# MoE layer after a conditioned MoE, one core: FFN slot results added into the output rows by accumulating scatters instead of stored, gathered and combined

## What was changed

The output is filled with `x` early on by 32 copies from device memory to device memory. A slot's result gets its bias and is then multiplied, row by row, by the share of the token that stands in that row (`scaled`, four buffers). One indirect DMA of GpSimd for each slot then adds the 128 rows into their output rows (`compute_op=ALU.add`). Each of these scatters waits until the one before it has landed, since two slots can hold the same token. The routing tables become three times as wide, to yield the token and the share (in two parts) of each slot row; rows of padding get an index out of bounds. The slot buffers, the gathers of results, the combining steps and the stores of the output are gone.

```diff
+    R_WIDE = (R_EVEN[0], 3 * R_EVEN[1], 3 * R_EVEN[2])
+    PAD_AT = 1 << 20
...
-    LAST_DEAD = 2
+    FILL = -(-NT // (HALF - XB))
...
+        slot_out = [None] + [sb(f"slot_out{n}", [P, R_EVEN[n]], U32) for n in (1, 2)]
+        slot_share = [None] + [sb(f"slot_share{n}", [P, R_EVEN[n]], F32) for n in (1, 2)]
...
+            def fill_out(k):
+                for n in range(k * FILL, min((k + 1) * FILL, NT)):
+                    sp.dma_start(outf[n * P:(n + 1) * P, :], xf[n * P:(n + 1) * P, :]).then_inc(out_filled, 16)
...
+                    if b < KEPT // XB - 1:
+                        fill_out(b * XB + t)
...
-            def store_ffn(n, s, b):
-                sp.wait_ge(res_ready[n], s + 1)
-                sp.dma_start(ffn_out[n - 1][bass.ds(s * P, P), :], res[:, pair(n, b), :]).then_inc(res_stored[n][b % 2], 16)
...
-            def store_out(f, b):
-                sp.wait_ge(f_done, f + 1)
-                sp.dma_start(outf[bass.ds(f * P, P), :], fin_o[:, b, :]).then_inc(f_stored[b], 16)
...
+            for g in range(2 * NF - FD, 2 * NF):
+                sp.wait_ge(f_stored[g % FD], scattered(g, g % FD))
...
-            def gather_z(n, f, b, first=False, last=False):
-
-                if not first:
-                    pool.wait_ge(f_done, f - FD + 2)
-                pool.wait_ge(f_col_copied, f + 1)
-                if not last:
-                    copy_token_cols(n, f + 1 - R_FROM[n], (b + 1) % 4, f_col_copied)
-                for k in range(TOP):
-                    gather_by(token_col[:, b, k:k + 1], fin_z[:, b, k, :], ffn_out[n - 1], f_gathered[b])
...
-            for b in range(2):
-                pool.wait_ge(res_stored[2][b], all_turns(NF, b))
-            for j in range(HALF):
-                for k in range(TOP):
-                    gather_by(pos[2][:, k, j:j + 1], last_z[:, j, k, :], ffn_out[1], last_gathered[j])
...
+            def gather_ffn(g):
+
+                n, s = (1, g) if g < NF else (2, g - NF)
+                if s >= 3:
+                    pool.wait_ge(turned[n], s - 2)
+                elif n == 2:
+                    pool.wait_ge(turned[1], NF + s - 2)
+                gather_by(idx[n][:, s:s + 1], slot_rows[:, g % ROWS_RING, :], y_rows[n - 1], gathered[n][s % ROWS_RING])
+
+            def add_slot(g):
+
+                n, s = (1, g) if g < NF else (2, g - NF)
+                pool.wait_ge(res_ready[n], s + 1)
+                if g:
+                    pool.wait_ge(f_stored[(g - 1) % FD], scattered(g - 1, (g - 1) % FD))
+                nc.gpsimd.indirect_dma_start(
+                    out=outf, out_offset=bass.IndirectOffsetOnAxis(ap=slot_out[n][:, s:s + 1], axis=0),
+                    in_=scaled[:, g % FD, :], in_offset=None, bounds_check=T - 1, oob_is_err=False,
+                    compute_op=ALU.add).then_inc(f_stored[g % FD], 16)
+
+            for g in range(ROWS_RING):
+                gather_ffn(g)
+            pool.wait_ge(out_filled, 16 * NT)
+            for g in range(2 * NF):
+                if g + ROWS_RING == NF:
+                    pool.wait_ge(routed[2], 1)
+                    pool.wait_ge(o_stored, 16 * HALF)
+                if g + ROWS_RING < 2 * NF:
+                    gather_ffn(g + ROWS_RING)
+                add_slot(g)
...
+                if n == 1 and c == 0:
+                    for b in range(2):
+                        dve.wait_ge(c_stored[b], all_turns(HALF, b))
                 chunk_lo, chunk_hi = [P, CHUNK, P], [P, CHUNK, R_EVEN[n]]
                 tt(r.hot_lo[:, c % 2, :, :], lane[:, :].unsqueeze(1).to_broadcast(chunk_lo),
                    lo[:, pairs].unsqueeze(2).to_broadcast(chunk_lo), ALU.is_equal)
-                after(tt(r.hot_hi[:, c % 2, :, :], slot_tile[:, 0:R_EVEN[n]].unsqueeze(1).to_broadcast(chunk_hi),
+                hot_tile = r.hot_hi[:, c % 2, :, 0:R_EVEN[n]]
+                after(tt(hot_tile, slot_tile[:, 0:R_EVEN[n]].unsqueeze(1).to_broadcast(chunk_hi),
                          hi[:, pairs].unsqueeze(2).to_broadcast(chunk_hi), ALU.is_equal))
-                tt(r.hot_hi[:, c % 2, :, :], r.hot_hi[:, c % 2, :, :].bitcast(F32),
-                   token[:, first_tile:first_tile + CHUNK].unsqueeze(2).to_broadcast(chunk_hi),
+                for h in range(2 if n else 0):
+                    part = r.share_hl[:, h, :, :].rearrange("p k j -> p (k j)").bitcast(F32)
+                    ins = tt(r.hot_hi[:, c % 2, :, (1 + h) * R_EVEN[n]:(2 + h) * R_EVEN[n]], hot_tile.bitcast(F32),
+                             part[:, pairs].unsqueeze(2).to_broadcast(chunk_hi), ALU.mult)
+                if n:
+                    after(ins)
+                value = r.token_1 if n else token
+                tt(hot_tile, hot_tile.bitcast(F32),
+                   value[:, first_tile:first_tile + CHUNK].unsqueeze(2).to_broadcast(chunk_hi),
...
+                        after(copy(r.share_hl[:, 0, :, :], share[n][:, :, :]))
+                        tt(r.share_hl[:, 1, :, :], share[n][:, :, :], r.share_hl[:, 0, :, :].bitcast(F32), ALU.subtract)
+                        after(ts(r.token_1[:, :], token[:, 0:tiles], 1.0, None, ALU.add))
...
-                    copy(idx[n][:, :], rt[n].idx_sum[:, :]).then_inc(routed[n], 1)
+                    if n == 0:
+                        copy(idx[n][:, :], rt[n].idx_sum[:, :]).then_inc(routed[n], 1)
+                    else:
+
+                        wide = R_EVEN[n]
+                        found = r.idx_sum[:, 0:wide]
+                        tt(slot_share[n][:, :], r.idx_sum[:, wide:2 * wide], r.idx_sum[:, 2 * wide:3 * wide], ALU.add)
+                        after(ts(r.spread[:, :], found, 0.0, float(PAD_AT), ALU.is_equal, ALU.mult))
+                        after(tt(r.spread[:, :], r.spread[:, :], found, ALU.add))
+                        after(ts(slot_out[n][:, :], r.spread[:, :], float(R_FROM[n] * P - 1), None, ALU.add))
+                        ts(idx[n][:, :], found, 1.0, 0.0, ALU.subtract, ALU.max).then_inc(routed[n], 1)
...
+                place = ring(n, b)
                 dve.wait_ge(out_done[n], s + 1)
                 if not first:
-                    dve.wait_ge(res_stored[n][b % 2], turns(s - 2, b % 2))
-                elif n == 2:
-                    last = NF + s - 2
-                    dve.wait_ge(res_stored[1][last % 2], turns(last, last % 2))
-                tt(res[:, pair(n, b), :], ps_o[pair(n, b)], bias[:, bass.ds(e, 1), :].rearrange("p a n -> p (a n)"),
-                   ALU.add).then_inc(res_ready[n], 1)
+                    dve.wait_ge(f_stored[place], scattered((n - 1) * NF + s - FD, place))
+                row = scaled[:, place, :]
+                tt(row, ps_o[pair(n, b)], bias[:, bass.ds(e, 1), :].rearrange("p a n -> p (a n)"),
+                   ALU.add).then_inc(biased[n], 1)
+                dve.wait_ge(biased[n], s + 1)
+                ts(row, row, slot_share[n][:, bass.ds(s, 1)], None, ALU.mult).then_inc(res_ready[n], 1)
...
-            def output(n, f, b, first=False):
-                j = f - R_FROM[n]
-                dve.wait_ge(f_x_loaded[b], F_X_BEFORE + turns(f, b, FD))
...
-                stt(out=fin_o[:, b, :], in0=fin_z[:, b, 0, :], scalar=share[n][:, 0, bass.ds(j, 1)],
-                    in1=x_rows, op0=ALU.mult, op1=ALU.add).then_inc(f_half, 1)
-                dve.wait_ge(f_half, f + 1)
-                stt(out=fin_o[:, b, :], in0=fin_z[:, b, 1, :], scalar=share[n][:, 1, bass.ds(j, 1)],
-                    in1=fin_o[:, b, :], op0=ALU.mult, op1=ALU.add).then_inc(f_done, 1)
...
+            for s in range(ROWS_RING):
+                ffn_step(2, s, s)
+            tail = NF - 1 - (NF - 1) % ROWS_RING
+            run(dve, lambda s, b: ffn_step(2, s, b), ROWS_RING, tail, ROWS_RING)
...
-            for j in range(HALF):
-                k = j * LAST_LOADS // HALF
-                dve.wait_ge(f_x_loaded[k % FD], last_x_count(k))
-                dve.wait_ge(last_gathered[j], last_before[j] + 16 * TOP)
-                stt(out=last_z[:, j, 0, :], in0=last_z[:, j, 0, :], scalar=share[2][:, 0, j:j + 1],
-                    in1=last_x[:, j, :], op0=ALU.mult, op1=ALU.add).then_inc(f_half, 1)
-                dve.wait_ge(f_half, HALF + j + 1)
-                stt(out=last_x[:, j, :], in0=last_z[:, j, 1, :], scalar=share[2][:, 1, j:j + 1],
-                    in1=last_z[:, j, 0, :], op0=ALU.mult, op1=ALU.add).then_inc(f_done, 1)
```

More of the change, by code:

```diff
@@ L93, in moe_kernel @@
     cond_out = nc.dram_tensor("cond_slots", (R_SLOTS[0] * P, D), F32).ap()
-    ffn_out = [nc.dram_tensor(f"ffn_slots{n}", (R_SLOTS[n] * P, D), F32).ap() for n in (1, 2)]
     p_rows = nc.dram_tensor("p_rows", (T // 2, D), F32).ap()
@@ L177, in moe_kernel @@
         until(nc.sbuf_usable_end)
+        at(leak_end)
+        slot_out = [None] + [sb(f"slot_out{n}", [P, R_EVEN[n]], U32) for n in (1, 2)]
+        slot_share = [None] + [sb(f"slot_share{n}", [P, R_EVEN[n]], F32) for n in (1, 2)]
+        until(hid_T_at)
         at(leak_at)
@@ L230, in moe_kernel @@
```

(125 more changed lines are left out.)

## The computation

```python
def _L0_ffn_ref(inputs, Wg, We, be):
    logits = jnp.einsum('bsd,ed->bse', inputs, Wg)
    topw, sel = jax.lax.top_k(logits, K)
    topw = jax.nn.softmax(topw.astype(jnp.float32), axis=-1).astype(inputs.dtype)
    cw = jnp.sum(jax.nn.one_hot(sel, E, dtype=topw.dtype) * topw[..., None], axis=-2)
    y = jnp.einsum('bsd,eod->bseo', inputs, We) + be
    return jnp.einsum('bseo,bse->bso', y, cw)
...
x = x + _L0_ffn_ref(_L0_cond_ref(x, cond_64, ...), ...)
```

## Baseline

| | before |
|---|---|
| time, median of 3 (us) | 1094.99 (1094.51 to 1097.07) |
| the profiled execution's own time (us) | 1097.7 |
| its span (us) | 1096.0 |
| TensorE matmul busy | 1002.8 us, 92% |
| VectorE busy | 615.8 us, 56% |
| GpSimd busy | 339.2 us, 31% |
| mean granted TensorE clock | 0.961 |
| moved by DMA | 225.10 MB, mean 205 GB/s |

### Its profile

The page is one execution under the profiler, slowest core; times in us unless marked ns, Lnnn a source line. Parts: engine busy times, 40 slices in busy tenths (PEclk is TensorE's granted clock), DMA queues, the critical chain, the costliest instruction groups (busy, mean ns, idle before and its releaser), DMA issues.

```text
span 1096.0 us, 18373 instructions
## 1 busy us (share of the span) xinstructions
PE 1002.8 (92%) x4720; PEld 772.7 (71%) x4721; DVE 615.8 (56%) x1001; ACT 311.4 (28%) x588; POOL 339.2 (31%) x458
## 2 busy tenths in 40 slices
PE   7999999598999999999989999999899999999900
PEld 6778888365666666666658888887787887888700
DVE  5766653554555555555465555766565644666444
ACT  4412224232333333333342223333311111111100
POOL 0000022423233323000046431122333335767165
PEclk9999999699999999999999999999899999999955
DMA  8711246778878787433469773454654457999797
GB/s 309 254 52 39 77 160 225 256 245 268 252 242 252 235 255 230 141 115 113 134 195 302 234 259 108 138 154 125 219 162 146 150 167 246 321 325 310 262 301 237
DMA packets 144871, 225.10 MB, mean 205 GB/s; under 512 B 15272, under 2 KB 76200, under 8 KB 144696
## 3 DMA queue, kind: packets, MB, share of 16 engines
q1 hardware_dynamic: 114928, 127.44, 34.5%
q0 software_dynamic: 27824, 93.34, 27.9%
q10 hardware_dynamic: 2072, 3.71, 1.0%
HBM read 145.79 MB, written 78.64 MB: 205 GB/s over the span
## 4 chain that ended last, share of the span: by engine, by line
PE 84%; DMA 4%; POOL 4%; DVE 3%; issue 3%; ACT 1%; SPq 0%; ACTq 0%; POOLq 0%; DVEq 0%
PE ps_gu L1064 32%; PE ps_o L1064 22%; PE ps_o L1161 11%; POOL last_z L823 3%; PE ps_gu L979 2%; PE ps_hT L979 2%; PE ps_xT L979 2%; PE ps_o L1112 2%; PE ps_yT L979 2%; PE ps_o L1011 1%; DMA rows<-x_slots 1%; PE ps_r L1201 1%; PE ps_r L1039 1%; PE ps_yT L1201 1%; PE ps_yT L1112 1%
## 5 line engine op out<-in xcount | busy, mean ns | idle before, releaser
L1064 PE MATMUL ps_gu<-gu_w,rows_T 128*128 x852 | 243.8, 436 | 12.3 <-DVE rows_T L1839 8.5
L1064 PE MATMUL ps_o<-ffn_w,rows_T 128*128 x936 | 238.9, 404 | 2.1 <-DVE rows_T L1839 1.7
L1064 PEld LDWEIGHTS ps_gu<-gu_w,rows_T 128*128 128x128 f32 x852 | 165.0, 194 | 80.0 <-issue 46.0
L1064 PEld LDWEIGHTS ps_o<-ffn_w,rows_T 128*128 128x128 f32 x936 | 171.8, 190 | 39.2 <-issue 3.4
L823 POOL DMA_INDIRECT gather_ring<-in_x,idx x71 | 74.1, 1044 | 288.4 <-DMA x_slots<-gather_ring 170.8
L1161 PE MATMUL ps_o<-down_w,hid_T 128*128 x284 | 133.8, 593 | 1.1 <-ACT hid_T L1376 0.6
L1839 DVE TENSOR_TENSOR rows_T<-ps_xT,rows_T 128x512 fp32r<-128x512 f32 x126 | 86.9, 689 | 77.4 <-ACT rows_T L1376 77.1
L1376 ACT ACTIVATE rows_T<-ps_xT 128x512 fp32r<-128x512 f32 x126 | 76.0, 603 | 119.2 <-PE ps_xT L979 104.8
L2024 DVE TENSOR_TENSOR res<-ps_o,bias 128x512 f32<-128x512 f32 x78 | 53.9, 691 | 91.8 <-PE ps_o L1064 77.3
L1064 PE MATMUL ps_gu<-sh_w,rows_T 128*128 128x512 f32 x384 | 98.7, 404 | 1.2 <-ACT rows_T L1376 0.7
L1064 PE MATMUL ps_gu<-x_T,sh_w 128*128 128x512 f32 x384 | 92.8, 396 | 0.0
(11 more groups left out here) (189 smaller groups left out, 1296.0 us busy)
## 6 DMA issues: line engine op xcount, KB each, us to landing
ffn_slots<-res SPq DMA_DIRECT2D x78, 256.0 KB, 2.9
rows<-x_slots SPq DMA_DIRECT2D x284, 64.0 KB
cond_slots<-res SPq DMA_DIRECT2D x71, 256.0 KB, 2.9
x_slots<-gather_ring POOLq DMA_DIRECT2D x35, 512.0 KB, 5.4
we_raw<-in_L_ffn_We SPq DMA_DIRECT2D x32, 256.0 KB, 4.2
x_in<-in_x SPq DMA_DIRECT2D x7, 1024.0 KB, 7.5
gu_raw<-in_L_cond_w_gate SPq DMA_DIRECT2D x8, 512.0 KB, 3.8
gu_raw<-in_L_cond_w_up SPq DMA_DIRECT2D x8, 512.0 KB, 5.3
```

The costliest lines, as they stand in the source:

```text
L1064: ins = pe.matmul(dst, lhs(l, c), rhs(r, c), start=n == 0, stop=n == len(steps) - 1)
```

## On the chip

The edit cost 10.7% of the run time.

| | before | after |
|---|---|---|
| time, median (us) | 1095.15 (1094.51 to 1097.07) | 1211.33 (1209.58 to 1216.87) |
| span of the profiled execution (us) | 1096.0 | 1208.5 |
| TensorE matmul busy (us) | 1002.8 | 1058.2 |
| GpSimd busy (us) | 339.2 | 375.5 |
| moved by DMA (MB) | 225.10 | 196.26 |

The change makes the kernel slower: the ratio after to before is 1.1066, with a 95% interval of 1.1027 to 1.1106. The medians are of four runs each. First the page after.

A forecast was written before the change was run, and what follows sets the result against it. The prediction took the serial chain of accumulating scatters, each waiting until the one before had landed, to bound the FFN stage: 792 + 78 x 4.75 = 1162 us, range 1085 to 1235.

The forecast's parts named there:

- The tail goes, and nothing else of the change costs time: After the last FFN slot: the 55 us of store, gathers and combining vanish; output fill, wider tables and scalings cost nothing.
- The scatter chain paces the stage: FFN stage: each scatter waits for the previous landing, giving a period near 4.75 us against TensorE's 3.24.
- The gather fits into the wait: FFN stage on GpSimd: a later slot's gather, 1 us of GpSimd, fits into the wait for a scatter.
- The landing: Each FFN scatter, issue to landing: a gather's 3.4 us, plus about half of 2.4 us for reading the output rows.
- the forecast's case for a faster kernel: FFN stage: accumulate costs nothing extra, scatter lands in about 3.2 us, time 1048 us; chance of faster 0.2.
- The wake-up: FFN scatter chain: some 0.2 us from one scatter's landing until the next, counted in every slot's period.
- The smaller terms: FFN chain: period near 4.75 us, chain counted from 792 us, all 78 slots at that same period.
- The forecast's strongest way to be faster: FFN stage: free accumulate, scatter landing like a store in about 3.2 us, TensorE keeps pace, 1048 us; faster 0.2.

## Afterwards

### Why the direction and the mechanism were right, and the period too short

The main cause of the slowdown is a serial chain. Two slots can hold the same token, so each accumulating scatter waits until the one before has landed, and an accumulating scatter of 256 KB takes 4.7 us to land, with 0.83 to 0.88 more in most intervals until the next starts. That is about 5.6 us for a slot with rows, in a stage where TensorE needs 3.24. Both factors are needed, as two runs show. With the wait taken away, by scattering into four tensors in turn that are not summed, the kernel took 1058.0 us; with the wait kept but the scatter overwriting its rows, so that it landed in 2.8 us, it took 1075.2. With both it takes 1211.3. The forecast was 1162 us.

- **The tail goes, and nothing else of the change costs time: right.** The forecast put the end near 1047 us if only the tail of gathers and combining vanished. With the slot results stored plainly and never added into the output, all else of the change in place, the kernel took 1048.3 us.
- **The scatter chain paces the stage: right.** The forecast had each scatter wait for the landing of the one before, and TensorE wait with it. The profile after shows landing, short gap, landing, with TensorE busy for 143 of 190 us, where it had been busy for 188. The Trainium skill ("DMA: Bandwidth & Descriptors", section "Rules for kernel authors") says why the wait can't simply be dropped: an accumulate reads its destination and writes it later, and another write landing in between is lost. No run here tries that; the four-tensor kernel avoids it by never having two such scatters in flight on one tensor.
- **The gather fits into the wait: right.** The forecast let GpSimd's gather for a later slot run while a scatter is in flight. Without gathers on GpSimd the median landing stayed at 4.7 us, and the kernel did not get faster (1230.9 us).
- **The landing, forecast at 3.4 + 1.2 = 4.6 us: nearly right as a sum, wrong in its parts.** The 3.4 was a gather's landing, the 1.2 an estimate for the adding. A scatter that only overwrites lands in 2.8 us, not in a gather's 3.4; the forecast's case for a faster kernel, with 3.2, was nearer there. But adding costs 1.9 us, not 1.2: 0.57 of it is on GpSimd, which stays busy for 1.58 instead of 1.01 us, and 1.3 come with the rows that are moved. That the two errors cancel is luck. The Trainium skill ("DMA: Bandwidth & Descriptors", section "Anatomy of one DMA — SWDGE (gpsimd) path") fits a DMA of GpSimd as 2.0 us plus its bytes at 436 GB/s, which for 256 KB makes an estimate of 2.6 us. The overwriting scatter at 2.8 us is close to it; a gather of the kernel before at 3.4 and the adding scatter at 4.7 are above it, and there the measurement decides.
- **The wake-up, forecast at 0.2 us: the step that failed.** This is the time from the landing of one scatter to the start of the next, and in this chain it is 0.83 to 0.88 us in most intervals. Some 0.68 us more in each of 77 intervals is 52 us, and the forecast of 1162 lay 49 us under the time. The bounds check is not the reason: without one the gap was 0.77 us. Nor is it the landing as such: where the scatters went to four tensors, the last two started 0.78 and 0.76 us after a result of VectorE that they waited for. In the trace before, the first tail gather started 0.26 us after the landing that it waited for; what makes a scatter differ from a gather here is open.
- **The smaller terms: several were off and nearly cancel.** The forecast's parts, 3.4 + 1.2 + 0.2, add up to 4.8 us, and it reckoned with 4.75; the landing of 4.7 us is thus 0.15 to 0.2 above what that leaves, some 14 us in all. Seven intervals with nothing but padding take 3.7 us and not 5.6, which gives back 13; the forecast counted every slot as full. The first scatter starts at 783 us and not at 792, since the first slot's matmuls started at 779.1 us already in the kernel before, and not near 788 as 78 periods counted back from the end had it. And 8.3 us follow the start of the last scatter in the profiled execution (1201.9 of 1210.2 us), where one period of 4.75 was counted.
- **The forecast's strongest way to be faster** asked for two things, an accumulate at no extra cost and a landing near 3.2 us, and expected 1048 us from them. The first did not hold. The run that overwrites shows what it would have given: 1075 us, faster than before, though not 1048, as its scatters still started 3.68 us apart on average.

### What to carry to other kernels

When DMAs must wait for one another because they add into the same rows, price the stage at landing plus restart for each of them, and compare that with the pace of the engine that led before; the mean bandwidth doesn't show such a limit (here 89 GB/s at a DMA share of 0.47). Such a chain is broken by several destinations in turn, with one sum at the end, if that sum costs less than the overlap gives: four of them gave back 153 us here, without the sum, whose cost no run shows. A removed tail is worth its own length once, while a longer period is paid for every tile: 44 us against 78 times some 2.1 us.

### What the runs showed of the hardware that was not expected

- An indirect scatter of 128 rows of 2 KB that overwrites lands in 2.8 us from its issue, faster than the gather of as many rows in the same kernel (3.4 us).
- Adding makes it 4.7 us: GpSimd works on it for 1.58 instead of 1.01 us, and the DMA engines are busier at like rates (0.77 at 144 GB/s against 0.41 at 133).
- A scatter whose indices are all out of bounds still takes 2.7 to 2.8 us when adding, 2.1 when overwriting. An empty slot is not free in a serial chain.
- Between the landing that a scatter waits for and its start lie 0.83 to 0.88 us with a bounds check and 0.77 without one; after a wait for VectorE's result it was 0.76 to 0.78 us. Without a wait, two indirect DMAs of GpSimd follow each other at 0.30 us.
- With TensorE waiting for the chain, its mean granted clock from 850 to 1040 us was 0.93, against 1.00 in the same stretch with four destinations. What set the pace there was the chain of scatters.
